# A routed feed-forward kernel: the expert bias b2 is weighted with per-token sums, and three combines move among the dense steps

## The diff under test

The four weights of a token are summed over ranks on VectorE before the turn (`wsum`, 128 x 512 per chunk, in place of 128 x 2048). TensorE turns 4 blocks per chunk instead of 16, ScalarE makes one copy of 512 columns instead of two of 1024, and four products of 512 columns stand in place of 16 of 128: the right side `b2_d` is b2 laid out block by block, so that one product gives four tiles. `b2_d`, `wsum` and `wsumT` lie in buffers of the experts' stage, hence the new wait of the loads. The dense weights are a slice of `wsum`. In the second pass chunk 0's add comes before the last combines, two combines stand between the two adds, and three go among the first dense steps.

```diff
-        weightsT = [[swish..., hid...], [xT..., hidT...]]
+        wsum = lin
+        wsumT = swish
+        b2_d = xP[:, 2, :].bitcast(F32)
+        own_block = nmax[:, 0, :]
+        dense_w = wsum[:, :, TD * NE:CT * NE]
...
 (sync, ahead of the experts' loads)
+            sp.wait_ge(b2_done, NCHUNK)
...
 (GpSimd: the paces keep their places, with the new counts)
-                    pool.wait_ge(b2_copied, 2)
+                    pool.wait_ge(b2_copied, 1)
-                    pool.wait_ge(b2_copied, 4 * NCHUNK)
+                    pool.wait_ge(b2_copied, 2 * NCHUNK)
...
 (ScalarE, add_b2, per chunk)
-                    for i in range(2):
-                        a.activation(weightsT[c][i], PS[:, 2 * i:2 * i + 2, :]..., ACT.Copy).then_inc(b2_copied, 1)
+                    a.activation(wsumT[:, c, :], PS[:, c, :], ACT.Copy).then_inc(b2_copied, 1)
...
 (VectorE, weigh_b2)
+                link(v.tensor_reduce(own_block, headcol[:]..., X_AXIS, ALU.add))
+                v.tensor_tensor(b2_d..., b2_s[:]....broadcast_to([P, GT, H]), own_block....broadcast_to([P, GT, H]),
+                                ALU.mult).then_inc(b2_spread, 1)
                 for c in range(NCHUNK):
                     if c:
-                        dve.wait_ge(b2_turned, f * NCHUNK + c)
-                    v.tensor_tensor(place..., chosen..., WTOP[c]..., ALU.mult).then_inc(weighted, 1)
-                    if f:
-                        v.tensor_reduce(dense_w[:, c, :], place..., X_AXIS, ALU.add).then_inc(dense_w_ready, 1)
+                        dve.wait_ge(weighted, f * NCHUNK + c)
+                    link(v.tensor_tensor(place..., chosen..., WTOP[c]..., ALU.mult))
+                    pl = place[:].rearrange("p (t k n) -> p k t n", k=2, n=2 * NE)
+                    link(v.tensor_tensor(pl[:, 0], pl[:, 0], pl[:, 1], ALU.add))
+                    v.tensor_tensor(wsum[:, c, :]..., pl[:, 0, :, 0:NE], pl[:, 0, :, NE:2 * NE],
+                                    ALU.add).then_inc(weighted, 1)
...
 (VectorE, dense)
                     step(e, e % 2)
+                    if CTA + 2 + e < TD:
+                        combine(NCHUNK, CTA + 2 + e, CTA + 3 + e)
...
 (VectorE, the end of the second pass)
             weigh_b2(1)
-            combine(NCHUNK, CTA, TD)
-            add_b2(1)
+            dve.wait_ge(combined, SUMMED[NCHUNK] + TOPK * CTA)
+            add_b2(1, 0)
+            combine(NCHUNK, CTA, CTA + 2)
+            add_b2(1, 1)
             dense()
...
 (TensorE, add_b2)
                 for c in range(NCHUNK):
-                    for b in range(NRG):
-                        last = turn(PS[:, b, :], place[:, b * GW:(b + 1) * GW], GT)
-                    last.then_inc(b2_turned, 1)
-                for c in range(NCHUNK):
-                    for i in range(2):
-                        pe.wait_ge(b2_copied, 2 * (f * NCHUNK + c) + i + 1)
-                        for t in range(CT // 2):
-                            last = te.matmul(PS[:, ..., t % GT * H:(t % GT + 1) * H],
-                                             weightsT[c][i][:, t * P:(t + 1) * P], b2_s[:], start=True, stop=True)
+                    turn(PS[:, c, :], wsum[:, c, :], GT).then_inc(b2_turned, 1)
+                    pe.wait_ge(b2_copied, n)
+                    for q in range(NRG):
+                        last = te.matmul(PS[:, (0 if c else 4) + q, :], wsumT[:, c, q * GW // GT:(q + 1) * GW // GT], b2_d,
+                                         start=True, stop=True)
                     last.then_inc(b2_done, 1)
```

More of the change, by code:

```diff
@@ L119, in build @@
         denseT = sb("denseT", [P, NCHUNK * P])
-        dense_w = sb("dense_w", [P, NCHUNK, NE])
         ident = sb("ident", [P, P])
@@ L198, in build @@
         kvd = sb("kvd", [P, 2, KVW])
-        weightsT = [[swish[:].rearrange("p s n -> p (s n)"), hid[:].rearrange("p s n -> p (s n)")],
-                    [xT[:].rearrange("p s n -> p (s n)"), hidT[:].rearrange("p s n -> p (s n)")]]
+        wsum = lin
[3 more added lines that the diff above has]
+        dense_w = wsum[:, :, TD * NE:CT * NE]
         drec = sb("drec", [P, 2, NHEAD])
@@ L219, in build @@
         EXPERT = PS[:, 7, 384:384 + NE]
-        WTOP = [PS[:, 5, 256 + c * PAIRS:256 + (c + 1) * PAIRS] for c in range(NCHUNK)]
+        WTOP = [PS[:, 2, 256 + c * PAIRS:256 + (c + 1) * PAIRS] for c in range(NCHUNK)]
         DH1 = [PS[:, 4, :], PS[:, 5, :]]
@@ L249, in build @@
         weighted = sem("weighted")
+        b2_spread = sem("b2_spread")
         b2_turned = sem("b2_turned")
@@ L277, in build @@
         denseT_ready = sem("denseT_ready")
-        dense_w_ready = sem("dense_w_ready")
         dh1_ready = sem("dh1_ready")
@@ L826, in add_b2 @@
                     act.wait_ge(b2_turned, f * NCHUNK + c + 1)
-                    for i in range(2):
-                        a.activation(weightsT[c][i], PS[:, 2 * i:2 * i + 2, :].rearrange("p b n -> p (b n)"), ACT.Copy)\
-                            .then_inc(b2_copied, 1)
+                    a.activation(wsumT[:, c, :], PS[:, c, :], ACT.Copy).then_inc(b2_copied, 1)
             add_b2(0)
@@ L856, in dense_step @@
                                      scale=dense_w[:, c, bass.ds(e, 1)]).then_inc(diag_ready, 1)
-            act.wait_ge(dense_w_ready, NCHUNK)
+            act.wait_ge(weighted, 2 * NCHUNK)
             sweep(act, 4, NE, 3, dense_body(dense_step))
@@ L1141, in combine @@
                     dve.wait_ge(hidT_ready, NGF - 1)
-                if ph != NCHUNK:
-                    dve.wait_ge(b2_added, ph // NCHUNK * NCHUNK + NCHUNK)
+                dve.wait_ge(b2_added, NCHUNK + 1 if ph == NCHUNK else ph // NCHUNK * NCHUNK + NCHUNK)
                 done = SUMMED[ph] + TOPK * first
@@ L1272, in weigh_b2 @@
                     link(v.tensor_copy(WTOP[c], wtop[:, c * PAIRS:(c + 1) * PAIRS]))
+                link(v.tensor_reduce(own_block, headcol[:].rearrange("p (i n) -> p i n", i=GT), X_AXIS, ALU.add))
+                v.tensor_tensor(b2_d.rearrange("p (i h) -> p i h", h=H), b2_s[:].rearrange("p (o h) -> p o h", o=1)
+                                .broadcast_to([P, GT, H]), own_block.rearrange("p (i o) -> p i o", o=1).broadcast_to([P, GT, H]),
+                                ALU.mult).then_inc(b2_spread, 1)
@@ new lines, in weigh_b2 @@
+                    link(v.tensor_tensor(place[:].rearrange("p (t e) -> p t e", e=NE),
+                                         chosen[:, c * PAIRS * NE:(c + 1) * PAIRS * NE].rearrange("p (t e) -> p t e", e=NE),
+                                         WTOP[c].rearrange("p (t o) -> p t o", o=1).broadcast_to([P, PAIRS, NE]), ALU.mult))
+                    pl = place[:].rearrange("p (t k n) -> p k t n", k=2, n=2 * NE)
+                    link(v.tensor_tensor(pl[:, 0], pl[:, 0], pl[:, 1], ALU.add))
@@ new lines, in weigh_b2, with add_b2 @@
+                    v.tensor_tensor(wsum[:, c, :].rearrange("p (t e) -> p t e", e=NE), pl[:, 0, :, 0:NE], pl[:, 0, :, NE:2 * NE],
+                                    ALU.add).then_inc(weighted, 1)
+            def add_b2(f, c):
+                dve.wait_ge(b2_done, f * NCHUNK + c + 1)
+                xc = X[:, c * CT * H:(c + 1) * CT * H]
+                b = 0 if c else 4
+                v.tensor_tensor(xc, xc, PS[:, b:b + 4, :].rearrange("p b n -> p (b n)"), ALU.add).then_inc(b2_added, 1)
@@ L1337, in _ @@
             weigh_b2(0)
-            add_b2(0)
+            for c in range(NCHUNK):
+                add_b2(0, c)
             experts(0)
@@ L1560, in add_b2 @@
                 for c in range(NCHUNK):
-                    pe.wait_ge(weighted, f * NCHUNK + c + 1)
-                    if c:
-                        pe.wait_ge(b2_copied, 2 * (f * NCHUNK + c))
-                    for b in range(NRG):
-                        last = turn(PS[:, b, :], place[:, b * GW:(b + 1) * GW], GT)
-                    last.then_inc(b2_turned, 1)
-                for c in range(NCHUNK):
-                    for i in range(2):
-                        pe.wait_ge(b2_copied, 2 * (f * NCHUNK + c) + i + 1)
-                        for t in range(CT // 2):
-                            last = te.matmul(PS[:, (0 if c else 4) + 2 * i + t // GT, t % GT * H:(t % GT + 1) * H],
-                                             weightsT[c][i][:, t * P:(t + 1) * P], b2_s[:], start=True, stop=True)
+                    n = f * NCHUNK + c + 1
+                    pe.wait_ge(weighted, n)
+                    turn(PS[:, c, :], wsum[:, c, :], GT).then_inc(b2_turned, 1)
+                    pe.wait_ge(b2_copied, n)
+                    if c == 0:
+                        pe.wait_ge(b2_spread, f + 1)
+                    for q in range(NRG):
+                        last = te.matmul(PS[:, (0 if c else 4) + q, :], wsumT[:, c, q * GW // GT:(q + 1) * GW // GT], b2_d,
+                                         start=True, stop=True)
                     last.then_inc(b2_done, 1)
```

## The program it belongs to

```python
g = t @ gate_w.T + gate_b                        # t: normalised tokens, 32 experts
vals, idx = jax.lax.top_k(g, 4)
w = softmax(vals)
combine = zeros(T, 32).at[arange(T)[:, None], idx].add(w)
h = swiglu(einsum('th,efh->tef', t, w1) + b1)
out = einsum('tef,efh->th', h * combine[:, :, None], w2) + combine @ b2
x = x + 0.5 * (x_normalised + out)
```

## Where the time went without the edit

| | |
|---|---|
| time, median of 3 | 694.25 us (693.9 to 695.03) |
| profiled execution | 697.09 us, span 695.4 us, mean granted clock 0.863 |
| TensorE busy (PE) | 547.9 us (79%) |
| VectorE busy (DVE) | 448.0 us (64%) |
| ScalarE busy (ACT) | 428.5 us (62%) |
| GpSimd busy (POOL) | 505.4 us (73%) |
| granted clock, 60 to 110 us / 110 to 210 / 602 to 621 / 621 to 692 | 0.88 / 0.95 / 1.00 / 0.91 |

### Profiler output for the unedited kernel

How to read it: one execution, slowest core, us unless ns; L and a number is a source line. 1 busy time by engine, 2 the same in 40 slices (tenths; PEclk the granted TensorE clock), 3 DMA queues, 4 the chain that set the end, 5 groups by cost and what they waited for, 6 DMA issues and landing times. The chain is left out here.

```text
span 695.4 us, 12540 instructions
## 1 busy us (share of the span) xinstructions
PE 547.9 (79%) x3192; PEld 450.3 (65%) x3193; DVE 448.0 (64%) x1302; ACT 428.5 (62%) x909; POOL 505.4 (73%) x535
## 2 busy tenths in 40 slices
PE   6248979999959999485714947699996999789990
PEld 3144275998849898254602636389985999779990
DVE  6889332656527778477994777466553677777763
ACT  3839432777637777494844838477774777627770
POOL 3677777777767777577677777777775777677775
PEclk9556999999979999797555965799998999999996
DMA  7999117787598996221111111569768999532222
GB/s 265 409 359 340 51 54 146 202 223 213 164 178 187 215 212 173 77 53 51 50 50 53 54 53 50 130 179 222 216 182 180 200 218 225 157 94 51 64 67 73
DMA packets 143280, 106.74 MB, mean 154 GB/s; under 512 B 112160, under 2 KB 119552, under 8 KB 143104
## 3 DMA queue, kind: packets, MB, share of 16 engines
q1 hardware_dynamic: 127360, 73.62, 40.9%
q0 software_dynamic: 15872, 32.54, 17.3%
HBM read 25.31 MB, written 55.57 MB: 116 GB/s over the span
## 5 line engine op out<-in xcount | busy, mean ns | idle before, releaser
L637 POOL DMA_INDIRECT YG<-ys,row x248 | 249.5, 1006 | 93.9 <-issue 80.6
L612 POOL DMA_INDIRECT xs<-planes,row x248 | 245.5, 990 | 79.1 <-issue 67.4
L1458 PE MATMUL PS<-W,xT 128*128 x744 | 184.3, 392 | 13.7 <-ACT xT L734 13.5
L1458 PEld LDWEIGHTS PS<-W,xT 128*128 128x128 f32 x744 | 137.8, 195 | 34.1 <-issue 16.4
L1098 DVE TENSOR_SCALAR lin<-PS 128x512 f32<-128x512 f32 (+1 forms) x94 | 64.5, 686 | 96.0 <-ACT swish L722 90.7
L1468 PE MATMUL PS<-W,hidT 128*128 x744 | 99.4, 276 | 0.7 <-issue 0.2
L734 ACT ACTIVATE xT<-xP 128x512 uint16<-128x512 uint16 x96 | 74.7, 779 | 34.0 <-DMA xP<-xs 34.0
L1468 PEld LDWEIGHTS PS<-W,hidT 128*128 128x128 f32 x744 | 90.4, 192 | 2.6 <-issue 2.4
L722 ACT ACTIVATE swish<-PS 128x512 f32<-128x512 f32 (+1 forms) x94 | 55.7, 593 | 51.2 <-PE PS L1458 50.4
L717 ACT ACTIVATE yrow<-PS 128x512 f32<-128x512 f32 (+1 forms) x94 | 55.7, 593 | 29.0 <-PE PS L1468 27.0
L1104 DVE SCALAR_TENSOR_TENSOR hid<-swish,cap,lin 128x512 f32<-128x512 f32 (+1 forms) x94 | 70.8, 753 | 2.9 <-issue 0.2
(11 more groups left out here) (201 smaller groups left out, 863.9 us busy)
## 6 DMA issues: line engine op xcount, KB each, us to landing
ys<-yrow SPq DMA_DIRECT2D x94, 256.0 KB
xs<-YG SPq DMA_DIRECT2D x6, 2048.0 KB, 13.6
W<-in_w12T SPq DMA_DIRECT2D x1, 6144.0 KB, 33.7
xs<-planes,row POOLq DMA_INDIRECT x248
YG<-ys,row POOLq DMA_INDIRECT x248, 2.6
xP<-xs SPq DMA_TRANSPOSE x96
out<-X SPq DMA_DIRECT2D x6, 256.0 KB
X<-in_x SPq DMA_DIRECT2D x4, 256.0 KB, 3.5
```

The source lines that it names most:

```text
L612: pool.indirect_dma_start(out=xs[c].bitcast(U16), out_offset=bass.IndirectOffsetOnAxis(ap=row[:, i:i + 1], axis=0), in_=planes[:, (c * CT ...
L637: pool.indirect_dma_start(out=YG[:, t * TOPK + k, :], out_offset=None, in_=ys[c], in_offset=bass.IndirectOffsetOnAxis(ap=row[:, i:i + 1], ...
L1458: last = te.matmul(h1, xT[:, r, q * P:(q + 1) * P], W[:, bass.ds(es[q], 2 * H)], start=True, stop=True)
```

## Measured

The kernel needs nearly the same time, 0.22% more.

| | before | changed |
|---|---|---|
| time, median of 31 runs each | 694.96 us (691.83 to 697.88) | 696.28 us (694.11 to 698.32) |
| ratio | | 1.0022, 95% interval 1.0012 to 1.0032 |
| profiled execution | 697.09 us, span 695.4 | 696.54 us, span 694.8 |

The profiled execution of before is a late one among its runs (697.09 against a median of 694.96), that of the changed kernel is an ordinary one. So the two spans must not be subtracted; the traces are read stretch by stretch.

The account below looks back on a forecast made before the run. GpSimd's 496 indirect transfers, some 640 of the 695 us, were taken to bound the kernel. Tail gain of 1 to 2.5 us, less perhaps 1 and 0 to 1, summed to about 0.5 us faster: 693.8 us, between 691.3 and 696.6.

Parts of the forecast that it names:

- nothing in the first pass on the path: First pass: b2 term ends 5 us earlier, counted as no gain because the experts wait for scattered rows, not the add.
- at most 1 us of held scatters there: Front of the kernel: four new sums run beside scatters and can lengthen one or two, costing 0 to 1 us.
- 1 to 2.5 us back at the end less 1 us: Tail: splitting five combines returns 1 to 2.5 us; new SBUF sums and three combines among dense steps take perhaps 1.
- neither is on the path: b2 term ends 5 us earlier in first pass, 1 us in second; neither was held to move the kernel's end.
- its strongest way to be wrong: Before the experts: filler ends near 110 us, TensorE idles, first groups run at half speed; about 696.5 us, no separate chance.
- 28 turns less in each pass: Both passes: count of TensorE turns the change was said to take away per pass, beside three 1.02 us copies.
- TensorE's work was priced at little: b2 products: 32 become 8 with the same number of columns, so TensorE was said to save little there.

## Looking back

### Why the prediction was wrong

The forecast was a gain of half a microsecond (693.8 us): nothing in the first pass on the path, at most 1 us of held scatters there, and 1 to 2.5 us back at the end less 1 us. Measured is a loss of 0.22% (1.0012 to 1.0032).

**Main cause.** The new first pass, beside the new second pass, costs some 3 us on the path, in two ways at once: GpSimd's scatters are held by the new sums, and TensorE starts the experts at the low clock. With both taken away and the rest of the change kept, the kernel took 692.87 us in the mean against 695.94 for the changed kernel on the same chip: 3.07 us, give or take 0.9. That is more than the whole loss. With only the first pass put back to its old form the ratio to the kernel before is 0.9972 instead of 1.0022, which says the same.

**What the two ways are.** (a) The sums of the placed weights read both operands from SBUF. A scatter that starts while one runs is held: 1.81 and 1.48 us instead of 0.96, 1.37 us in all. With one operand of each sum in PSUM the scatters beside them took 0.96. The Trainium skill (SBUF — State Buffer, sections "Who interferes with whom" and "Summary: rules for kernel authors") says that a VectorE instruction with two SBUF inputs contends with a GpSimd instruction that reads SBUF, and that the one that starts second is blocked until the first finishes. The trace agrees, if GpSimd's issue of an indirect transfer counts as such a read: the two held scatters ended 0.83 and 0.84 us after the sums. The first of these sections also tells of a probe in which a tensor_tensor, the instruction of these sums, did not stall such a DMA; here it did, and the measurement decides. (b) The b2 term ends 4.6 us earlier, and with it the filler that was to keep TensorE's clock up until the first rows arrive. TensorE idled 6.65 us, the granted clock from 114 to 124 us was 0.66 instead of 1.00, and the first product group took 5.95 us instead of 3.72.

**The step that failed: "neither is on the path".** The forecast put the earlier end of the first pass's b2 term at nothing, because the experts wait for scattered rows and not for the add. The first half was right and the conclusion wrong: an earlier end is not neutral where filler is timed by it. The forecast named this as its strongest way to be wrong (the filler ends early, the clock falls, the first groups run at half speed), at 696.5 us against the measured 696.28, with the right mechanism, but put none of it into the sum. That the number came so close is in part luck: it stood for the low clock alone, and the measured time has the held scatters and the gain at the end in it too. The rows for it were at hand: filler that began behind the adds and ended 0.35 us ahead of the first product.

**The size of the held scatters.** The forecast's sum had 0 to 1 us; 1.37 us was measured, and it stays. Of the eleven traces taken, four have both effects, five neither, and two have one each. The four with both start the first gather of pass one 3.1 to 4.1 us later than the five with neither, and the next pass's first scatter 1.5 to 4.8 us later (3.0 us between the means). With scatters held by 0.90 us and the clock kept the gather was about 1.2 us late; with the clock low and no scatter held by a sum, about 2.0 us. Together that is 3.2 of the 3.6 us between the group means. GpSimd does its 496 transfers in a row, so what delays one is given back only at a wait.

**The shares of the two.** They are not settled in time at the end. The kernel with the clock effect alone had a ratio of 1.0011 (0.9992 to 1.003), which leaves room for either. With the sums alone added to the kernel before the ratio was 0.9997 (0.9976 to 1.0019), although a scatter was held by 0.90 us. A longer filler was to take the clock effect away alone and did not: it ended 2.13 us early and the clock fell again.

**The end.** Here the mechanism was right. Twenty combines in a row held a gather in each of the three traces with the old order, all five tiles' combines in a row (3.64, 3.11 and 3.37 us), while beside the eight in a row of the new order gathers took 0.94 to 1.05 us. The order of the end put alone into the kernel before gave a ratio of 0.9984 (0.9967 to 1.0001), about 1 us, and with the new second pass 0.9972, 1.9 us. The forecast had 1 to 2.5 us back less about 1 us; more was left of it than that, and it hides most of the 3 us: 3.07 less 1.9 leaves 1.2, and 1.3 was measured between the medians.

**The dense part, the second half of "neither is on the path".** The dense part was called off the path, as it ended at 680 us with gathers until 691, and the b2 term of the second pass was forecast to end 1 us earlier. It takes 2.1 us longer instead (from 18.9 to 21.0 us, from the copies of the weights to the first dense product): its first four products run mostly at 1.2 GHz (6.24 us; the next four take 3.70). As it also begins 1.5 us later, the dense steps start at 624.44 instead of 620.83, and they take 2.4 us longer, with three combines put between them. The dense result is added at 685.38 instead of 679.37. In this trace the last combine still waits 1.39 us for its gather. In the second trace of the changed kernel it waits for none: the dense result is added at 686.31, the last combine starts 4.49 us later, and the dense chain sets the end. With the first pass put back the dense chain sets the end too, and both the dense result and the end come 3.9 us earlier. So beside the new end a delay made in the first pass can reach the end through the dense chain, which the forecast had as slack.

**A slip in the forecast's counts.** It has 28 turns less in each pass; the blocks go from 32 to 8, which is 24. Nothing hangs on it, since TensorE's work was priced at little.

**Open.** The two passes do not add up. To the kernel before, the new second pass alone has a ratio of 0.9972 (0.9959 to 0.9985), the new first pass alone 1.0005 (0.999 to 1.0019), and both together 1.0022: neither half alone is clearly slower, and the 3 us are shown only beside the new second pass, although both effects are in the trace of the first pass alone too. One reading, which no run tested, is the slack of the dense chain: in the kernel before the last combine came 12.4 us after the dense result, where 4.49 us were enough in the changed kernel's second trace, so that a delay there is absorbed.

### What to carry to other kernels

Work that is taken off an engine is not free of effect when something is timed by its end: look for filler, paces and buffers behind it, and move them with it. Beside an engine that issues indirect transfers without a pause, choose where operands lie before counting columns: here sums with one operand in PSUM cost the transfers nothing, and the same sums in SBUF held those that started during them, by 0.52 and 0.85 us. An engine or a chain that ends 11 us ahead of the end is not free of the path once a change moves its start: look again at what is last in the changed kernel. When two small effects are suspected, first take both away and see whether the whole loss is gone; single removals of a microsecond are lost in a spread of 1 us from run to run.

### What the runs showed of the hardware

- Whether a transfer is held depends on the order of starts. One that began 0.25 us after the start of a 1.23 us sum took 1.81 us; one that began 0.20 us before such a sum took 0.95 us, and its successor 1.00. Two scatters and two gathers held by such sums in the changed kernel all ended 0.81 to 0.84 us after the sum.
- A row of short instructions can hold a transfer for longer than one of them. Beside twenty combines in 5.71 us one gather took 0.94 us and the next 3.64, so it was held over several combines; beside eight in 2.19 us none took more than 1.05.
- TensorE, after filler at full clock, still had 2.4 GHz behind an idle time of 1.56 us (first product group 3.72 us), and lost it behind one of 2.13 us (5.40 us): there the granted clock was 1.00 from 116 to 117 us, 0.69 from 117 to 118, as the first product began at 117.11, and 0.50 from 118 to 120.
- Fewer instructions did not mean less TensorE time: 4 products of 512 columns took 3.70 us, 16 of 128 columns about 3.7 us (two halves, begun 1.79 us apart, of 1.95 us each), at the same clock.
